# Adding the light and heavy networks' results by accumulating DMAs instead of on VectorE and GpSimd

## The edit

- The heavy result is scaled by a factor per chosen row on ScalarE while it is taken out of PSUM; its bias is added by one more matmul per half image into PSUM (`ones` by `b2h`, a constant laid out once in the attention phase; the light stages use the same for theirs).
- The factors of all rows are computed once as [8, 512], stored to DRAM and gathered for each image by two more indirect DMAs into `chosen`, which has two buffers. The same semaphore counts the gathers of rows and of factors.
- In the first network the light result is stored to DRAM (`rest`), the indirect scatter adds the heavy result there, and a DMA adds `rest` into x in SBUF. In the second, x is stored to the output during hawk, a DMA adds the light result to it in DRAM, and the indirect scatter adds the heavy result.
- `join`, `combine`, `coefficients`, the read back and the final stores from the heavy phase are gone.
- VectorE ranks all four tiles behind the first low part and makes the row numbers behind the second; TensorE spreads the ranks ahead of the first down product.

```diff
+        rest = nc.dram_tensor("rest", [B * N, C], F32, kind="Internal").ap()
+        factors = nc.dram_tensor("factors", [B * N, 1], F32, kind="Internal").ap()
+        token_rows = named(flat=flat, tiles=flat.rearrange("(c p) d -> p c d", p=P), factors=factors, factor_rows=factors.rearrange("(b n) o -> b (n o)", b=B))
+        rest_rows = named(flat=rest, tiles=rest.rearrange("(c p) d -> p c d", p=P))
+        out_rows = named(flat=out.rearrange("b n c -> (b n) c"), tiles=out_rows)
...
+            def rest(b):
+                if f == 0:
+                    sp.wait_ge(s.f_lt, 2 * (b + 1))
+                    sp.dma_start(out_rows.tiles[:, b * T:(b + 1) * T, :], kept.light[:, b * T:(b + 1) * T, :]).then_inc(s.f_rest_rows, 16)
+
             for b in range(B):
                 sp.wait_ge(s.f_y, n0 + b + 1)
                 sp.dma_start(token_rows.tiles[:, b * T:(b + 1) * T, :], w.y[:, b % PAIR, :, :]).then_inc(s.f_ys1 if b % PAIR else s.f_ys0, 16)
+                if b >= 4:
+                    rest(b - 4)
...
+            sp.wait_ge(s.f_sel, 2 * (f + 1))
+            sp.dma_start(token_rows.factor_rows, kept.factor[:, :]).then_inc(s.f_selrows, 16)
+            for b in range(4, B):
+                rest(b)
...
-            nc.vector.tensor_scalar(kept.coef[:, :, :], kept.col[:, :, :], -1.0 / KEY_SCALE, 1.0, ALU.mult, ALU.add).then_inc(s.b_sel, 1)
-            v.wait_ge(s.b_sel, SEL_STEPS * f + 1)
-            nc.vector.scalar_tensor_tensor(kept.sel[:, :, :], kept.col[:, :, :], 1.0 / KEY_SCALE, kept.coef[:, :, :], ALU.mult, ALU.add).then_inc(s.b_sel, 1)
-            v.wait_ge(s.b_sel, SEL_STEPS * (f + 1))
             v.wait_ge(r.r_first, f + 1)
             v.wait_ge(r.r_tie, 2 * (f + 1))
             for t in range(T):
                 rank(nc, v, f, 0, t, bc, s, g, kept)
-            coefficients(nc, v, f, 0, s, kept)
             v.wait_ge(r.r_const, CONSTS * (f + 1))
             chosen_rows(nc, v, f, 0, rank_rows, s, kept)
+            v.wait_ge(r.r_step, base + STEPS)
+            nc.vector.tensor_scalar(w.junk[:, :], kept.key[:, :], -1.0 / KEY_SCALE, 1.0, ALU.mult, ALU.add).then_inc(s.f_sel, 1)
+            v.wait_ge(s.f_sel, 2 * f + 1)
+            nc.vector.scalar_tensor_tensor(kept.factor[:, :], kept.key[:, :], 1.0 / KEY_SCALE, w.junk[:, :], ALU.mult, ALU.add).then_inc(s.f_sel, 1)
...
-            n = BIAS_STEPS * f + 1
-            nc.gpsimd.memset(w.blank[:, :], 0.0).then_inc(s.f_bias, 1)
-            pool.wait_ge(s.f_bias, n + 1)
-            nc.gpsimd.tensor_copy(w.b2[:, :], w.blank[:, :]).then_inc(s.f_bias, 1)
...
-            pool.wait_ge(s.f_bias, BIAS_STEPS * (f + 1))
+            pool.wait_ge(s.f_bias, f + 1)
...
     v.wait_ge(s.b_num, IDX_STEPS * n + SLOTS)
     first = kept.firsts[:, b:b + 1] if isinstance(b, int) else kept.firsts[:, bass.ds(b, 1)]
     nc.vector.tensor_scalar(kept.idx[:, b, :], kept.num[:, :], first, None, ALU.add).then_inc(s.b_num, 1)
-    v.wait_ge(s.b_gat, 16 * SLOTS * n)
-    nc.vector.tensor_scalar(kept.to_gather[:, :], kept.num[:, :], first, None, ALU.add).then_inc(s.b_num, 1)
-
-
-def gather_rows(nc, pool, f, b, token_rows, s, kept):
+
+
+def gather_rows(nc, pool, f, b, par, token_rows, s, kept):
 
     n = B * f + b
     wait_apart(pool, s.f_ys0, s.b_num, IDX_STEPS * (n + 1))
+    wait_apart(pool, s.f_ys0, s.b_gat, 32 * SLOTS * n)
+    nc.gpsimd.tensor_copy(kept.to_gather[:, :], kept.idx[:, b, :]).then_inc(s.b_tog, 1)
     wait_apart(pool, s.f_ys0, s.b_tr, n)
+    wait_apart(pool, s.f_ys0, s.b_tog, n + 1)
     for k in range(SLOTS):
         nc.gpsimd.indirect_dma_start(kept.rows[:, k, :], None, token_rows.flat[:, :], bass.IndirectOffsetOnAxis(ap=kept.to_gather[:, k:k + 1], axis=0),
+                                     bounds_check=B * N - 1, oob_is_err=False).then_inc(s.b_gat, 16)
+    if isinstance(b, int) and b == 0:
+        pool.wait_ge(s.f_selrows, 16 * (f + 1))
+    if not (isinstance(b, int) and b < 2):
+        wait_apart(pool, s.f_ys0, s.b_o, n - 1)
+    for k in range(SLOTS):
+        nc.gpsimd.indirect_dma_start(kept.chosen[:, par, k:k + 1], None, token_rows.factors[:, :], bass.IndirectOffsetOnAxis(ap=kept.to_gather[:, k:k + 1], axis=0),
                                      bounds_check=B * N - 1, oob_is_err=False).then_inc(s.b_gat, 16)
 
 
...
-                pe.wait_ge(s.b_gat, 16 * SLOTS * (n + 1))
+                pe.wait_ge(s.b_gat, 32 * SLOTS * (n + 1))
...
                     pe.wait_ge(s.b_o, n - 1)
+                if p == 0:
+                    for k in range(SLOTS):
+                        nc.tensor.matmul(acc[par][:, k * C:(k + 1) * C], g.ones[:, :], g.b2h[:, :], start=k == 0, stop=False, skip_group_check=True)
...
                 up(b, par, 2)
+                if more2:
+                    spread_ranks(nc, pe, f, b + 2, rank_rows, s, g, kept)
                 down(b, par, 0)
                 up(b, par, 3)
-                if more2:
-                    spread_ranks(nc, pe, f, b + 2, rank_rows, s, g, kept)
                 down(b, par, 1)
...
+            def output(b, par):
+                n = n0 + b
+                act.wait_ge(s.b_dn, PAIRS * (n + 1))
+                act.wait_ge(s.b_sca, 16 * SLOTS * n)
+                act.wait_ge(s.b_gat, 32 * SLOTS * (n + 1))
+                for k in range(SLOTS):
+                    last = nc.scalar.activation(w.o[:, k, :], acc[par][:, k * C:(k + 1) * C], ACT.Copy, scale=kept.chosen[:, par, k:k + 1])
+                last.then_inc(s.b_o, 1)
+
             def body(b, par, prev2, prev, more, more2):
                 gelu(b, 0)
                 gelu(b, 1)
+                if prev:
+                    output(b - 1, 1 - par)
                 if more:
                     hi_gathered(b + 1, 1 - par)
...
-            def output(b, par):
-                n = n0 + b
-                v.wait_ge(s.b_dn, PAIRS * (n + 1))
-                v.wait_ge(s.b_sca, 16 * SLOTS * n)
-                nc.vector.tensor_copy(w.to_scatter[:, :], kept.idx[:, b, :]).then_inc(s.b_ids, 1)
-                nc.vector.tensor_tensor(w.o[:, :, :], acc[par][:, :].rearrange("p (k c) -> p k c", k=SLOTS),
-                                        g.b2h[:, :].unsqueeze(1).broadcast_to([P, SLOTS, C]), ALU.add).then_inc(s.b_o, 1)
-
-            def combine(b):
-                n = n0 + b
-                v.wait_ge(s.b_join, n + 1)
-                v.wait_ge(s.b_ld, 16 * (n + 1))
-                for t in range(T):
-                    col = b * T + t
-                    nc.vector.scalar_tensor_tensor(g.x[:, col, :], w.back[:, t, :], kept.coef[:, b, t:t + 1],
-                                                   g.x[:, col, :], ALU.mult, ALU.add).then_inc(s.b_x, 1)
-
             def moments(b):
                 if f == 0:
-                    wait_apart(v, g.loaded, s.b_x, T * (n0 + b + 1))
+                    wait_apart(v, g.loaded, s.b_add, 16 * (b + 1))
                     row_moments(nc, v, b, g, s.b_mom)
 
             def body(b, par, prev2, prev, more, more2):
                 lo_gelu(b, 0)
-                if prev2:
-                    combine(b - 2)
                 if more2:
-                    ranks(b + 2, (0,))
+                    ranks(b + 2, range(T))
                 lo_gelu(b, 1)
-                if prev:
-                    output(b - 1, 1 - par)
                 if more:
                     lo_gathered(b + 1, 1 - par)
                 if more2:
-                    ranks(b + 2, (1, 2))
+                    chosen_rows(nc, v, f, b + 2, rank_rows, s, kept)
                 lo_gelu(b, 2)
-                if more2:
-                    ranks(b + 2, (3,))
-                    coefficients(nc, v, f, b + 2, s, kept)
+                lo_gelu(b, 3)
                 if prev2:
                     moments(b - 2)
-                lo_gelu(b, 3)
-                if more2:
-                    chosen_rows(nc, v, f, b + 2, rank_rows, s, kept)
 
             v.wait_ge(r.r_all, 16 * (B - 1) * (f + 1))
             lo_gathered(0, 0)
             ranks(1, range(T))
-            coefficients(nc, v, f, 1, s, kept)
             chosen_rows(nc, v, f, 1, rank_rows, s, kept)
             steps(body)(v)
-            combine(B - 2)
             moments(B - 2)
...
-            def join(b):
-
-                xs = g.x[:, bass.ds(b * T, T), :]
-                pool.wait_ge(s.f_lt, 2 * B * (f + 1))
-                nc.gpsimd.tensor_tensor(xs, xs, kept.light[:, bass.ds(b * T, T), :], ALU.add).then_inc(s.b_join, 1)
+            def add_light(b):
+
+                if f == 1:
+                    if isinstance(b, int) and b == 0:
+                        pool.wait_ge(s.f_lt, 2 * B * (f + 1))
+                        pool.wait_ge(s.f_store, 16 * B)
+                    nc.gpsimd.dma_start(out_rows.tiles[:, bass.ds(b * T, T), :], kept.light[:, bass.ds(b * T, T), :], accum_op=ALU.add).then_inc(s.b_add, 16)
+
+            def add_rest(b):
+
+                if f == 0:
+                    wait_apart(pool, g.loaded, s.b_sca, 16 * SLOTS * (b + 1))
```

(137 more changed lines are left out.)

24 lines of the change are left out of this document (6 added, 18 removed).

## The computation

```python
x = L0_attn_a_x                                  # (8, 512, 256) float32
x = x + attention(layernorm(x))                  # linear attention, 32 heads
x = x + ffn(layernorm(x))
x = x + hawk(layernorm(x))                       # gated linear recurrence, 384 wide
x = x + ffn(layernorm(x))

def ffn(x):                                      # the same weights both times
    light_out = net(x, gamma_light, w1_light, b1_light, w2_light, b2_light)      # 128 hidden
    sel_scores, sel_idx = coor_descent_route(x, routing_token, 256)   # 50 steps, then top_k of 512 rows
    routed = x[batch_range, sel_idx]
    heavy = net(routed, gamma_heavy, w1_heavy, b1_heavy, w2_heavy, b2_heavy)     # 1024 hidden
    heavy = heavy * sel_scores[..., None]
    return light_out + zeros_like(x).at[batch_range, sel_idx].set(heavy)
# net: RMS norm, gelu(h @ w1 + b1) @ w2 + b2
```

## Baseline

| quantity | value |
| --- | --- |
| time, median of 3 executions | 916.43 us (916.29 to 920.95) |
| the profiled execution: its time | 917.41 us |
| its span in the trace | 915.6 us |
| mean granted TensorE clock | 0.884 of full speed |
| busy: TensorE / VectorE / ScalarE / GpSimd | 684.3 / 695.6 / 446.1 / 358.9 us |
| ScalarE, one GELU of 128x256 out of PSUM | 0.449 us mean |
| GpSimd, one issue of an indirect gather | 1.059 us mean |
| GpSimd, `join` of one image in the second heavy stage | 2.385 us mean |
| TensorE idle, 785 to 901 us: for VectorE's ranks / for gathered rows | 9.0 / 3.5 us |
| TensorE idle, 285 to 420 us: for gathered rows / for ranks | 12.7 / 5.0 us |
| TensorE idle, 285 to 420 us: first hawk rows / next phase | 10.4 / 8.0 us |

### Its profile

One profiled execution on the slowest core, in us unless ns is written; L12 is line 12 of the kernel. 1 busy time (PEld: TensorE's weight loads), 2 busy tenths in 40 slices (PEclk: granted clock), 3 DMA queues, 4 the chain that ended last, 5 costly groups with the idle time before them and its releaser, 6 DMA issues. The chain is left out here.

```text
span 915.6 us, 13179 instructions
## 1 busy us (share of the span) xinstructions
PE 684.3 (75%) x4120; PEld 603.1 (66%) x4120; DVE 695.6 (76%) x1622; ACT 446.1 (49%) x812; POOL 358.9 (39%) x274
## 2 busy tenths in 40 slices
PE   3998899447737878846988988898824782888792
PEld 3787788436627778844767876786623672788792
DVE  4588987787747788756769999999788674687852
ACT  5433344047625343433767867687614672444440
POOL 2744322087214343331155523552516730344341
PEclk9999999867959998987999999999875795899997
DMA  9101000021020211210000000000002202023333
GB/s 348 60 1 52 0 0 1 0 93 69 25 92 29 76 58 57 70 44 27 0 1 1 1 0 0 0 1 0 1 0 87 75 24 92 24 82 103 103 108 123
DMA packets 28608, 44.16 MB, mean 48 GB/s; under 512 B 2304, under 2 KB 23296, under 8 KB 27920
## 3 DMA queue, kind: packets, MB, share of 16 engines
q1 hardware_dynamic: 25344, 35.16, 11.1%
q0 software_dynamic: 3072, 8.39, 2.7%
q10 hardware_dynamic: 144, 0.02, 0.0%
HBM read 26.76 MB, written 16.81 MB: 48 GB/s over the span
## 5 line engine op out<-in xcount | busy, mean ns | idle before, releaser
L1277 ACT ACTIVATE h_gh<-h_hid,g_vec 128x256 fp32r<-128x256 f32 x128 | 61.0, 476 | 115.7 <-PE h_hid L86 115.7
L1162 POOL DMA_INDIRECT k_rows<-tokens,k_to_gather x32 | 33.9, 1059 | 133.7 <-issue 78.5
L1312 DVE TENSOR_TENSOR h_gl<-h_hid,h_gh 128x512 fp32r<-128x512 f32 x64 | 44.1, 689 | 50.7 <-ACT h_hid L1278 49.0
L976 DVE SCALAR_TENSOR_TENSOR l_junk<-l_exp,l_u,l_kth 8x512 f32<-8x512 f32 x100 | 73.8, 738 | 4.6 <-ACT l_exp L906 1.3
L86 PE MATMUL h_hid<-h_yg_h,g_w_h 128*128 128x256 f32 x256 | 76.7, 300 | 0.0
L1822 POOL TENSOR_TENSOR h_si<-h_si,h_xc 128x512 f32<-128x512 f32 x21 | 34.5, 1660 | 107.2 <-ACT h_si L1611 107.2
L86 PE MATMUL h_acc<-g_w_h,h_gh 128*128 128x256 f32 x256 | 76.0, 297 | 0.0
L86 PE MATMUL h_ring<-h_xc_h,g_gw_h 128*128 128x512 f32 x144 | 61.3, 426 | 18.7 <-ACT k_keys L1640 16.1
L86 PE MATMUL h_hid<-h_yg_l,g_w_h 128*128 128x256 f32 x256 | 74.8, 292 | 0.0
L86 PE MATMUL h_hid<-h_yg_h,g_w_l 128*128 128x256 f32 x256 | 74.5, 291 | 0.0
L86 PE MATMUL h_acc<-g_w_l,h_gh 128*128 128x256 f32 x256 | 74.5, 291 | 0.0
(11 more groups left out here) (312 smaller groups left out, 2314.5 us busy)
## 6 DMA issues: line engine op xcount, KB each, us to landing
tokens<-l_y SPq DMA_DIRECT2D x16, 512.0 KB, 2.8
h_back<-tokens SPq DMA_DIRECT2D x16, 512.0 KB, 3.9
k_keys<-key_rows SPq DMA_DIRECT2D x14, 256.0 KB, 4.5
out<-g_x SPq DMA_DIRECT2D x7, 512.0 KB, 2.9
g_x<-in_x SPq DMA_DIRECT2D x2, 1536.0 KB, 11.9
raw_ff<-in_w SPq DMA_DIRECT2D x2, 1152.0 KB, 17.0
raw_ff<-in_gw SPq DMA_DIRECT2D x1, 1152.0 KB, 5.2
g_x<-in_x SPq DMA_DIRECT2D x2, 512.0 KB, 5.2
```

The source lines that it names most:

```text
L976: nc.vector.scalar_tensor_tensor(w.junk[:, :], exps, u, w.kth[:, :], ALU.min, ALU.mult, accum_out=w.u[:, (j + 1) % 2:(j + 1) % 2 + 1]).the ...
L1162: nc.gpsimd.indirect_dma_start(kept.rows[:, k, :], None, token_rows.flat[:, :], bass.IndirectOffsetOnAxis(ap=kept.to_gather[:, k:k + 1], a ...
L1277: nc.scalar.activation(w.gh[:, p, u % 2, :], whole, ACT.Gelu, bias=g.b1[:, u:u + 1])
L1312: nc.vector.tensor_tensor(w.gl[:, p, :, :], hid[p][:, :].rearrange("p (u s) -> p u s", u=2), w.gh[:, p, :, :].bitcast(F32), ALU.subtract). ...
```

## Measured

Change in run time: +8.3%.

The kernel after takes 993.47 us (991.3 to 994.77, four executions) against 916.38 us; the ratio is 1.083, 95% interval 1.079 to 1.087. It is slower by 77 us. The profiled execution has a span of 992.8 us; the mean granted clock of TensorE is 0.845 (0.884 before).

The account below looks back on a forecast made before the run. The prediction took TensorE, nearly full in the heavy stages and held by a new wait before each turning, as the bound. It summed 916 + 66 + 17 - 16 = 983 and predicted 982 us, range 955 to 1006.

Parts of the forecast that it names:

- a new wait ahead of each turning: Heavy stages: turning of image i waits for factors, whose gathers wait for image i-2's output; period 21.1 us; slower 0.92.
- The size of the wait: Ahead of each turning in the heavy stages: two scalings, then a pair of indirect gathers (4.9 us); TensorE idles 5.8 us per image.
- The clock behind the wait: TensorE's steps after each such wait in the heavy stages: 2.3 us added per image for the lower clock.
- The term of the heavy stages: Images 2 to 7 of both heavy stages: period 21.1 us, 5.5 more per image, +66 us.
- The first two images of a stage: Start of each heavy stage: second pair of gathers, and for the first the factors' store; about 5 and 3.5 us, +17 in both.
- Hawk's start: Stage between the networks: begins sooner by one reading back and combine, -6 us.
- The end: End of the kernel, 904.73 to 915.6: shrinks to the scatter without reading back, combining, last store and VectorE's late output, -8 us.
- The light stages: Light stages: they lose the building of the bias, -2 us.
- The other side: Heavy stages: factors don't hold the turning, earlier ranking removes present waits; period 13.0 us, end about 880 us; faster 0.06.

## Looking back

### Why the prediction was right

The prediction was 982 us with a range of 955 to 1006 us and "slower" at 92%; 993.5 us were measured, 77 us more than before. The direction and most of the size come from the cause that it named. That the total is only 11 us off is in part luck: the terms for the heavy stages and their first images were some 18 us too large, and against that the start of hawk had the wrong sign (12 us) and the attention phase and hawk, 12 us longer, stood at nothing.

**The main cause, a new wait ahead of each turning: right, and shown by both removal and addition.** The change gathers a factor per chosen row into one of two buffers, so GpSimd issues the gathers for image i only when the output of image i-2 has been made; TensorE's turning of image i waits for them on the count it also uses for the rows, and this turning stands directly behind the products that this output needs. So TensorE, ScalarE, GpSimd and the DMA run one behind the other once per image. TensorE idled 76.8 us in 14 waits for the factors; 67 us of it lie in the twelve of this kind, the rest at image 1 of each stage. With a factor buffer for each image and no wait for the output, every DMA kept, the kernel took 914.5 us instead of 993.5; with the turning waiting for rows alone it took 912.5 us. The kernel before with only such a wait added took 972.3 us instead of 918.35. The load of the adding DMAs and of the doubled gathers, the strongest other cause, was there in full at 914.5 us.

**The size of the wait: right.** Forecast were 5.8 us of idle TensorE per image (two scalings, 0.9 us, and 4.9 us from an index to a turning); measured were 5.4 to 5.8.

**The clock behind the wait: right.** Forecast were 2.3 us per image. Behind the last of these waits the turning took 1.12 us instead of 0.66, the first twelve matmuls 2.56 instead of 1.42 and the next twelve 1.86, with a granted clock of 0.51 for 5 us, the lower of its two levels (1.2 and 2.4 GHz); that adds up to some 2 us. The busy time of the same 650 matmuls in the second heavy stage rose by 8 us.

**The term of the heavy stages: too large.** The prediction put an image at 21.1 us, 5.5 more than before, +66 us for images 2 to 7 of both stages. Measured are 20.6 and 20.3 us in the two stages against 16.5 and 15.6, so 4.1 and 4.7 more, +53 us. The time of an image after is right within 0.8 us. For the time before, the first heavy stage was taken to be like the second, but it already lost more to late rows (15.7 us of waits against 6.4), and the new wait took the place of those.

**The first two images of a stage: too large as well.** Forecast +17 us for both stages, from a second pair of gathers and the store of the factors. In the second stage it is 8.5 us instead of 5.9 from the row numbers to the first turning, in the first stage 10.6 instead of 6.1; from the first to the second turning it is 16.2 and 16.3 instead of 13.7. That makes +12 us. The store of the factors held nothing up: in the second stage it went out at 811.56 us, and GpSimd went from the rows' gathers to the factors' with 0.30 us between. What held up the first stage the prediction didn't name: four stores of the light result, 512 KB each, go out together with image 0's gathers, the DMA engines are at least 90% busy, and the rows land 5.2 us after their issue and the factors 4.9, against 2.9 and 2.3 in the second stage.

**Hawk's start: the wrong way.** The prediction took 6 us off for the reading back and combining that go; the stretch became 6.1 us longer. The last matmul of the heavy stage came 2.4 us later after the last turning, which ran behind a wait at the lower clock; the norm of hawk's first rows waits for the variances, which now wait for an adding DMA into x (issued at 436.9 us, and VectorE goes on at 443.3), and TensorE idles 12.7 us instead of 10.4; and the block ends with an adding scatter, 1.6 us per issue instead of 1.0 and 3.9 us to landing instead of 2.4, so TensorE waits 9.3 us for the next block instead of 8.0. What the change removed there it put back as slower DMAs. With a factor buffer for each image the stretch is still 2.9 us longer than before; the rest, some 3 us, went with the new wait.

**The end: right in kind, 3 us short.** Forecast -8 us for the read back, the combining and the store that go. Measured from the last down matmuls to the end: 13.0 us instead of 18.3, so -5. ScalarE is done at 981.2 us, but the scatter also waits for the DMA that adds the light result, issued at 976.3 and landed at 982.8; GpSimd issues its first scatter only at 984.1, and the second takes 6.7 us from its issue to the end of the span.

**The light stages: the right way, and paid back.** Forecast were -2 us in both for the building of the bias that goes. To the row numbers of image 0 the first light stage took 0.7 us less and the second 2.7 us less; there TensorE had waited 2.4 us for rows that GpSimd normed late, and half a microsecond is left. The later first turning takes that back.

**What the sum left out:** the attention phase, +5.7 us, and hawk itself, +6.4 us. Neither is a matter of the new wait: the attention phase lies ahead of it, and hawk took as long, 240.7 us, with a factor buffer for each image. From 80 to 160 us the attention phase ran at a granted clock of 0.91 where it had 1.00; the same attention code took 193.4, 198.2 and 199.6 us in three kernels. Hawk from its second turning to its last product took 234.3 us before, 236.7 in the kernel before with the wait added, whose hawk code is unchanged, and 238.0 to 240.7 in the kernels with the change. So some 2 us of its growth come without a change of its code. The rest may be the norm of the last image's rows, now in the middle of VectorE's work in hawk, or the eight stores of x to the output that now run beside it; neither was tried, and the cause stays open. Putting the layout of the bias at the end of the attention phase gave 988.3 us and settled nothing, since kernels with the same attention code differ by more.

**The other side.** The prediction's strongest way to a faster kernel was that the factors don't hold the turning and an image takes 13.0 us, about 880 us in all. With the wait taken away an image took 13.3 us in the first heavy stage but 14.8 us in the second. How much of that is the earlier ranking's, and how much the work that VectorE lost, wasn't separated. The total was 914.5 us in one execution, 4 us below the median of a kernel before whose executions differ by 7 us, so it shows no gain: the 24 us saved in images 2 to 7 went again, for the most part, in the attention phase (+7), the first light stage (+4), from the first to the second turning of both stages (+5) and in hawk with its start (+9). As the timeline reads, GpSimd is the next bound: its adding scatters, the adding of the light result and four gathers take some 12 us of an image in the second stage. No run took work from it. The Trainium skill's page "DMA: Bandwidth & Descriptors", section "SWDGE vs HWDGE vs iDMA", says that accumulating during a DMA is open only to DMAs issued from GpSimd, whose cores compute the descriptors in software. In this case's kernels every adding DMA is issued from GpSimd, and the trace shows what that costs: a 512 KB transfer that adds takes 6.2 to 6.6 us from issue to landing, a plain one issued by SyncE 2.9 to 3.0, and GpSimd is busy up to 2 us with the issue.

### What to carry to other kernels

Before moving a small operand into a gather, ask what frees its buffer and who waits on the same count: where the release of a double buffer depends on the work directly ahead of the waiting instruction, nothing overlaps any more, here 5.4 to 5.8 us idle and about 2 us of lower clock per image. Six more buffers of 8 bytes per partition brought 993.5 us down to 914.5, a semaphore of its own for the factors to 912.5 (one execution each). And a change that frees a busy engine (VectorE lost 68 us of work) earns nothing while another engine's queue waits on a longer chain; the 24 us that images 2 to 7 of both stages took less than before showed only once that chain was cut.

### What was not expected of the hardware

- The attention phase, with the same code, was granted a clock of 1.00, 0.94 and 0.91 from 80 to 160 us in three kernels, and took 193.4, 199.6 and 198.2 us; differences of that size between kernels need to be placed in a stage before they are explained.
- An indirect scatter that adds costs GpSimd 1.60 us per issue against 1.00 for a plain one, and lands 3.9 us after its issue instead of 2.4. The last one of the kernel took 6.7 us to the end of the span.
- An indirect gather that goes out together with four plain 512 KB stores landed after 5.2 us instead of 2.9.
